# Two-layer decoder on one core: the order of TensorE's work inside an attention slot

## The chip, the cores and the metric

One Trainium2 chip, one NeuronCore of it. The metric is the device time of one execution in microseconds, lower is better. A program written by hand for each engine (TensorE, VectorE, ScalarE, GpSimd, SyncE), with all waits between them as semaphores set by hand.

## The reference

A decoder of two layers on x of 64 sequences by 64 positions by 128 features, with a context of the same shape, all float32. After each part stands a layer norm of input plus part.

```python
x = LN(x + attn0(x))            # 16 heads of 8, causal, ALiBi bias, one round
x = LN(x + mlstm(x, ctx, ctx))  # 8 heads, gates, stabilised parallel form
x = LN(x + ternary_ffn(x))      # quantised activations, ternary weights
x = LN(x + attn1(x))            # 16 heads, causal; three rounds: context goes back in as the query
x = LN(x + xattn1(x, ctx, ctx)) # 16 heads, keys and values from ctx, no mask
x = LN(x + moe(x))              # 8 experts, top 2, gated SiLU
```

A round of attention is `softmax(q k^T + mask) v` by head, over a sequence of 64 positions.

## The kernel before

The 4096 rows are 32 tiles of 128 rows (two sequences each), in 8 chunks of 4 tiles. The three attentions run in two segments of one software pipeline (`SEGMENTS`): segment 0 is attention 0 with 32 steps, and segment 1 is attention 1 with 96 steps (8 chunks by 3 rounds by 4 tiles, chunks in pairs called units, so that a unit has 24 steps), followed at once by the cross-attention with 32 steps. 160 steps in all. Between the segments stand the mLSTM and the ternary feed-forward; after segment 1 comes the mixture of experts.

A step `n` is one tile in one round, all 16 heads. It passes through the engines so:

1. TensorE, `score(n)` (line 690 on): where there is a mask, four bf16 matmuls write it into psS (line 698), and 16 small matmuls on 32 rows by 64 columns of the array add the scores (line 710). It waits for A["copied"] of step n-1, as psS holds one step.
2. ScalarE, `copied(n)` (line 1006): psS to sS, one of four buffers.
3. VectorE, `peak(n)` (line 1196): the maximum over the keys, by head.
4. GpSimd, `shift(n)` (line 542): subtracts it, in two halves.
5. TensorE, `turn(n)` (line 720): eight transposes into psT. It waits for A["prob"] of step n-1, as psT holds one step, and for the two halves of `shift(n)`.
6. ScalarE, `exps(n)` (line 1011): the exponential of psT into PT, one of three buffers; it sets A["prob"].
7. TensorE, `mix(n)` (lines 735 and 741): 32 matmuls with the values and 16 that give the sums, each counted as the trace counts them, into psV. It waits for A["prob"] of n and A["ctx_done"] of n-1.
8. VectorE, `context(n)` (lines 1202 and 1203): reciprocal of the sums and product, into q; A["ctx_done"].

A float32 matmul call appears in the trace as two records, a transpose as one (so 16 score records a step are 8 calls, 32 value records are 16, and 16 of sums are 8).

Each engine has a loop `attention(seg)` over slots `n`, written by hand, with these bodies:

```python
TensorE: score(n); turn(n - 2); mix(n - 3); items
ScalarE: copied(n); exps(n - 2); items
VectorE: peak(n); context(n - 3); items
GpSimd:  shift(n); items
```

LAG_T is 2 and LAG_M is 3. The items are the work of whole chunks, spread over slots by `items_of()`: x (transposes of a chunk, line 644), ctx (the same for the context), k and q (one matmul on 512 columns, line 678), v (32 small matmul records, line 653) and out (the output projection, line 686), all through one bank, psX. An item on TensorE waits until the item before has left psX (A["mix_free"]). ScalarE empties x (line 981), ctx (983), in attention 1 and the cross-attention k (997, four copies with a key mask) and q (1000), and v (994) except in attention 1, where VectorE does it (1186). VectorE empties k and q of attention 0 (1176; ScalarE then spreads k, line 976) and out (1164), which it follows with the moments and, in segment 1, with the normalising of the next x (1153). The bias product is a small one, once.

In segment 0 a chunk has four slots: x; k and ctx; v and q; out. In attention 1 a unit of 24 slots has out twice and x, k, v, q twice (in the last unit once); the cross-attention has x; k; v and q; out in four slots. The first slots of a segment and `hi` to `hi + 2`, where it drains, lack some of the parts.

Of the kernel before, what the change touches and what calls it, by code (L numbers as in the profile page):

```python
# [60 lines left out]
def need(eng, sem, value):  # L61

    if isinstance(value, int) and value <= 0:
        return
    eng.wait_ge(sem, value)
# [69 lines left out]
LAG_T, LAG_M = 2, 3  # L135
# [64 lines left out]
def items_at(seg, n):  # L200

    return [(ph, g) for ph, g in ITEMS[n] if (g < NCH) == (seg == 0)]
# [20 lines left out]
def decoder(nc, x_in, ctx_in, c32, c16, attn_w, ml_w, ffn_w, ffn_t, ffn_s, moe_c, moe_g, moe_w12, moe_w3, xg, yg, out):  # L223
# [3 lines left out]
    with ExitStack() as stack:  # L227
# [411 lines left out]
        def _(pe):  # L639
# [17 lines left out]
            def item(ph, gc):  # L657

                si, c = divmod(gc, NCH)
                st, wt, u = STAGES[si], wts[si], gc % 2  # L660
                need(pe, A["mix_free"], MIX[ph, gc])
                if (ph, gc) == ("out", NCH - 1):
                    pe.wait_ge(M["mix_free"], NP_)
                if ph == "x":
                    if st.first:
                        pe.wait_ge(A[f"x_in{u}"], 32 * (c // 2 + 1))
                    else:
                        pe.wait_ge(A["x_norm"], gc - NCH + 1)
                    mm = turn_chunk(xs[:, u, :])
                elif ph == "ctx":  # L670
                    pe.wait_ge(A[f"x_in{u}"], 32 * (c // 2 + 1))
                    mm = turn_chunk(ctx_raw[u])
                elif ph in ("k", "q"):
                    if (ph, gc) == ("k", 0):
                        pe.wait_ge(w_scaled, 1)
                    w = W_K if ph == "k" else W_Q
                    src = ctx_of(c) if st.kv_ctx and ph == "k" else xT[:, u, :]
                    mm = pe.matmul(psX[:, :], wt[:, w:w + P], src, start=True, stop=True)  # L678
                elif ph == "bias":
                    mm = pe.matmul(psX[:, 0:P], wt[:, W_VC:W_VC + P], wt[:, W_O:W_O + P], start=True, stop=True)  # L680
                elif ph == "v":
                    mm = values(ctx_of(c) if st.kv_ctx else xT[:, u, :], wt[:, W_V:W_V + P])
                else:
                    pe.wait_ge(A["ctx_done"], LAST[gc] + 1)
                    for t in range(TPC):
                        mm = pe.matmul(psX[:, t * P:(t + 1) * P], q[:, gc % HELD, t * P:(t + 1) * P], wt[:, W_O:W_O + P],
                                       start=True, stop=True)
                mm.then_inc(A["mix_full"], 1)

            def score(n):  # L690
                si, c, r, t = STEPS[n]
                st, gc = STAGES[si], si * NCH + c
                w = gc % HELD
                need(pe, A["copied"], n)
                if st.mask is not None:
                    m = cmask[:, P + SEQ * st.mask:P + SEQ * (st.mask + 1)]
                    for i in range(ROWS):
                        pe.matmul(psS[:, i * CW:i * CW + 256].rearrange("p (a k) -> p a k", a=4), cmask[:, 0:P],  # L698
                                  spread(m.unsqueeze(1), [P, 4, SEQ]), start=True, stop=False, skip_group_check=True)
                if r:  # L700
                    pe.wait_ge(A["ctx_done"], n - 2 * TPC + 1)
                elif t == 0:
                    pe.wait_ge(A["mix_free"], MIX["q", gc] + 1)
                    if st.first:
                        pe.wait_ge(A["k_up"], gc + 1)
                for b in range(2):
                    o = t * P + b * SEQ
                    for i in range(ROWS):
                        rows = slice(32 * i, 32 * i + 32)
                        mm = pe.matmul(psS[b * SEQ:(b + 1) * SEQ, i * CW:i * CW + 256].rearrange("p (a k) -> p a k", a=4),  # L710
                                       q[rows, w, o:o + SEQ], kbd[rows, w, :, o:o + SEQ], start=st.mask is None, stop=True,
                                       skip_group_check=True, tile_position=(32 * i, SEQ * b))
                mm.then_inc(A["score"], 1)

            def turn(n):
                need(pe, A["prob"], n)
                for j in range(8):
                    if j % 4 == 0:
                        pe.wait_ge(A["shifted"], 2 * n + 1 + j // 4)
                    mm = pe.transpose(psT[:, j * P:(j + 1) * P], sS[:, n % 4, j * P:(j + 1) * P], ident)  # L720
                mm.then_inc(A["turned"], 1)

            def mix(n):

                si, c, r, t = STEPS[n]
                gc = si * NCH + c
                pe.wait_ge(A["prob"], n + 1)
                need(pe, A["ctx_done"], n)
                if r == 0 and t == 0:
                    pe.wait_ge(A["mix_free"], MIX["v", gc] + 1)  # L730
                for b in range(2):
                    for o in range(2):
                        for i in range(ROWS):
                            j = 2 * i + o
                            pe.matmul(psV[32 * i:32 * (i + 1), b * SEQ:(b + 1) * SEQ], vbd[:, gc % HELD, 2 * t + b, j, :],  # L735
                                      PT[:, n % 3, j * P + b * SEQ:j * P + (b + 1) * SEQ], start=o == 0, stop=o == 1,
                                      tile_position=(0, 32 * i), skip_group_check=True)
                for o in range(2):
                    for i in range(ROWS):
                        j = 2 * i + o  # L740
                        mm = pe.matmul(psV[32 * i:32 * (i + 1), P:2 * P], cst[:, C_ROW + 32 * o:C_ROW + 32 * (o + 1)],  # L741
                                       PT[:, n % 3, j * P:(j + 1) * P], start=o == 0, stop=o == 1,
                                       tile_position=(0, 32 * i), skip_group_check=True)
                mm.then_inc(A["ctx_full"], 1)

            def attention(seg, extra=()):
                lo, hi = SEGMENTS[seg]
                for ph, gc in FIRST_ITEMS[lo]:
                    item(ph, gc)
                for n in range(lo, hi + LAG_M):  # L750
                    if n < hi:
                        score(n)
                    if lo <= n - LAG_T < hi:
                        turn(n - LAG_T)
                    if lo <= n - LAG_M < hi:
                        mix(n - LAG_M)
                    for ph, gc in items_at(seg, n):
                        if ph != "out" or gc != NCH - 1:
                            item(ph, gc)
                    for ph in (ML_AT.get(n, ()) if seg == 0 else ()):  # L760
                        ml_prepare(0, 0, ph)
                    for ph, gc in items_at(seg, n):
                        if ph == "out" and gc == NCH - 1:
                            item(ph, gc)

            def ml_prepare(c, u, ph):
# [24 lines left out]
                mm.then_inc(M["mix_full"], 1)  # L791

            attention(0)


# [82 lines left out]

            over_chunks(pe, None, (0, 0), lambda: ff_turn(0, 0), ff_body)
            attention(1)  # L880

            def g_turn(c, u):
# [767 lines left out]
```

## Time and profile before

| | us |
|---|---|
| median of 3 runs | 1307.24 |
| lowest, highest | 1301.4, 1319.81 |
| the profiled execution: its own time | 1308.44 |
| its span | 1306.5 |
| TensorE matmuls busy | 1068.8 (82%) |
| VectorE busy | 810.3 (62%) |
| GpSimd busy | 645.7 (49%) |
| ScalarE busy | 581.2 (44%) |

Busy times are sums over the records of one engine, as shares of the span. TensorE's weight loads are counted apart, as they run beside its matmuls. The slots lie between some 20 and 180 us (segment 0) and some 490 and 1000 us (segment 1).

### The profile page before, as it was taken

The numbers are of one execution on the slowest core, as the hardware profiler recorded it, in microseconds if no ns is written. First come the engines' busy times: TensorE is split into PE (matmuls) and PEld (weight loads), VectorE is DVE, ScalarE is ACT, GpSimd is POOL, SyncE is SP. The second block draws the span as 40 slices with busy tenths as digits, with TensorE's granted clock in tenths as the row PEclk, the third lists the DMA queues.
The fourth block names the chain that finished last, engine by engine and source line by source line (L and its number), as shares of the span: only waits on it lengthen the run. The fifth ranks groups of instructions, "written<-read, shape, count | busy, mean of one in ns | idle before, by whom it ended". The sixth has DMA issues, their size and how long they took to land.

```text
span 1306.5 us, 39001 instructions
## 1 busy us (share of the span) xinstructions
PE 1068.8 (82%) x16055; PEld 746.8 (57%) x16055; DVE 810.3 (62%) x2157; ACT 581.2 (44%) x832; POOL 645.7 (49%) x602
## 2 busy tenths in 40 slices
PE   5889879989895459999999999988886442999990
PEld 3556655555553335676676666655555441888870
DVE  2556575676656755777787787775666553554545
ACT  4565642332221016666656656666662000444433
POOL 5455440334333625566566565654543775344443
PEclk9999988887868559999999999998997555999995
DMA  5010002232211000000000000000002111222217
GB/s 185 18 35 19 14 7 95 92 111 74 86 68 69 0 1 3 3 4 3 3 3 3 3 3 3 3 3 2 3 3 87 46 51 49 58 60 57 57 36 193
DMA packets 49237, 52.59 MB, mean 40 GB/s; under 512 B 6564, under 2 KB 36773, under 8 KB 48822
## 3 DMA queue, kind: packets, MB, share of 16 engines
q1 hardware_dynamic: 35240, 24.05, 6.6%
q10 hardware_dynamic: 9504, 17.58, 3.5%
q0 software_dynamic: 4320, 8.47, 2.0%
q8 instruction: 131, 2.15, 0.7%
q14 instruction: 42, 0.34, 0.1%
HBM read 19.85 MB, written 28.58 MB: 37 GB/s over the span
## 4 chain that ended last, share of the span: by engine, by line
PE 55%; DVE 23%; ACT 9%; issue 5%; POOL 5%; DMA 2%; SPq 0%; ACTq 0%; DVEq 0%; POOLq 0%
PE psT L720 7%; PE psS L928 7%; PE psS L710 5%; PE psX L678 4%; PE psV L735 4%; DVE small L1196 4%; PE psV L942 4%; PE psS L698 3%; ACT sS L1006 3%; PE psV L741 3%; DVE rec L1202 3%; DVE stats L1129 2%; PE psT L820 2%; POOL sS L542 2%; ACT kbd L997 2%
## 5 line engine op out<-in xcount | busy, mean ns | idle before, releaser
L542 POOL TENSOR_TENSOR sS<-sS,small 128x512 f32<-128x512 f32 x320 | 327.0, 1043 | 299.1 <-DVE small L1196 299.0
L1196 DVE TENSOR_REDUCE small<-sS 128x16 f32<-128x1024 f32 x160 | 195.0, 1219 | 185.7 <-ACT sS L1006 175.8
L1006 ACT COPY sS<-psS 128x1024 f32<-128x1024 f32 x160 | 162.1, 1013 | 163.9 <-PE psS L710 163.1
L720 PE MATMUL psT<-cst,sS 128*128 128x128 f32 x1280 | 177.5, 282 | 0.1
L720 PEld LDWEIGHTS psT<-cst,sS 128*128 128x128 f32 x1280 | 139.9, 143 | 62.2 <-issue 61.9
L1011 ACT ACTIVATE PT<-psT 128x1024 f32<-128x1024 f32 x160 | 164.6, 1029 | 6.4 <-PE psT L720 6.3
L1202 DVE RECIPROCAL rec<-psV 128x128 f32<-128x128 f32 x160 | 151.9, 949 | 5.7 <-PE psV L741 5.5
L631 POOL DMA_INDIRECT yg<-kbd x71 | 68.9, 970 | 105.7 <-DVE kbd L1498 101.3
L710 PE MATMUL psS<-kbd,q 32*64 32x256 f32 x2560 | 113.3, 411 | 0.0
L735 PE MATMUL psV<-PT,vbd 128*32 128x64 f32 x5120 | 105.1, 223 | 3.4 <-DVE q L1203 3.1
L741 PE MATMUL psV<-PT,cst 128*32 128x128 f32 x2560 | 100.2, 274 | 0.0
L735 PEld LDWEIGHTS psV<-PT,vbd 128*32 128x32 f32 x5120 | 79.7, 110 | 30.8 <-issue 30.6
L928 PE MATMUL psS<-vbd,kbd 128*128 x284 | 96.4, 462 | 0.5 <-DVE kbd L1485 0.5
L579 POOL TENSOR_TENSOR small<-small,cst 128x32 f32<-128x32 f32 x8 | 43.3, 5416 | 83.4 <-DVE small L1310 83.4
L698 PE MATMUL psS<-cmask 128*128 128x256 bf16 x512 | 79.2, 278 | 0.1
L617 POOL DMA_INDIRECT xg<-kbd,vm x64 | 63.6, 993 | 28.4 <-issue 28.4
L1491 DVE TENSOR_TENSOR kbd<-kbd,psS 128x342 f32<-128x342 f32 x71 | 36.3, 511 | 64.6 <-PE psS L928 64.6
L678 PE MATMUL psX<-xT,wts 128*128 128x512 f32 x80 | 52.0, 736 | 29.7 <-ACT vbd L994 24.2
L1098 ACT COPY kbd<-psT 114x384 f32<-114x384 f32 x71 | 34.0, 478 | 78.8 <-PE psT L935 78.8
L942 PEld LDWEIGHTS psV<-w,kbd 114*128 114x128 f32 x426 | 58.5, 191 | 15.6 <-issue 1.9
L741 PEld LDWEIGHTS psV<-PT,cst 128*32 128x32 f32 x2560 | 65.5, 110 | 0.0
L1054 ACT ACTIVATE sS<-psT 128x512 f32<-128x512 f32 x32 | 19.1, 597 | 101.8 <-PE psT L820 101.7
(199 smaller groups left out, 1778.6 us busy)
## 6 DMA issues: line engine op xcount, KB each, us to landing
xg<-filler ACTq DMA_DIRECT2D x66, 260.0 KB, 2.4
kbd<-xg SPq DMA_DIRECT2D x71, 65.0 KB
vbd<-in_w_e SPq DMA_DIRECT2D x1, 2736.0 KB, 9.5
xs<-in_x SPq DMA_DIRECT2D x8, 256.0 KB, 3.2
vm<-in_ctx SPq DMA_DIRECT2D x8, 256.0 KB, 3.7
mkbd<-ctxT SPq DMA_DIRECT2D x64, 32.0 KB, 2.0
ctxT<-yg SPq DMA_DIRECT2D x8, 256.0 KB, 4.0
sS<-yg SPq DMA_DIRECT2D x8, 256.0 KB, 5.0
```

Source lines behind the costliest of these rows:

```text
L542: g.tensor_tensor(p, p, spread(rmax[n % 3][:, 8 * h:8 * h + 8].unsqueeze(2), [P, 8, SEQ]), ALU.subtract).then_inc(A["shifted"], 1)
L698: pe.matmul(psS[:, i * CW:i * CW + 256].rearrange("p (a k) -> p a k", a=4), cmask[:, 0:P], spread(m.unsqueeze(1), [P, 4, SEQ]), start=True ...
L710: mm = pe.matmul(psS[b * SEQ:(b + 1) * SEQ, i * CW:i * CW + 256].rearrange("p (a k) -> p a k", a=4), q[rows, w, o:o + SEQ], kbd[rows, w, : ...
L720: mm = pe.transpose(psT[:, j * P:(j + 1) * P], sS[:, n % 4, j * P:(j + 1) * P], ident)
L735: pe.matmul(psV[32 * i:32 * (i + 1), b * SEQ:(b + 1) * SEQ], vbd[:, gc % HELD, 2 * t + b, j, :], PT[:, n % 3, j * P + b * SEQ:j * P + (b + ...
L741: mm = pe.matmul(psV[32 * i:32 * (i + 1), P:2 * P], cst[:, C_ROW + 32 * o:C_ROW + 32 * (o + 1)], PT[:, n % 3, j * P:(j + 1) * P], start=o ...
L928: pe.matmul(pair[b % 2][:, h * CW:h * CW + HID], xTb[b % 2], w12[:, bass.ds(e * (2 * HID) + h * HID, HID)], start=True, stop=True).then_in ...
L942: mm = pe.matmul(psV[:, 0:P], hidT[b % 2][0:HC, p * P:(p + 1) * P], w3[:, bass.ds(e * (3 * P) + p * P, P)], start=p == 0, stop=p == 2)
L1006: act.copy(sS[:, n % 4, :].rearrange("p (i k) -> p i k", i=ROWS), sS_bank[:, :, 0:256]).then_inc(A["copied"], 1)
L1011: act.activation(PT[:, n % 3, :], psT[:, :], ACT.Exp).then_inc(A["prob"], 1)
L1196: dve.tensor_reduce(rmax[n % 3], sS[:, n % 4, :].rearrange("p (h k) -> p h k", h=16), AX.X, ALU.max).then_inc(A["peak"], 1)
L1202: a_chain.link(dve.reciprocal(rec[:, n % 2, :], psV[:, P:2 * P]))
```

## The change

In TensorE's slot the transposes of the step two back are issued first, then mask and scores of the new step, then values and sums of the step three back, then the items. Nothing else is touched: the loops of ScalarE, VectorE, GpSimd and SyncE, the semaphores and what each wait counts are as before.

```diff
                 for n in range(lo, hi + LAG_M):
+                    if lo <= n - LAG_T < hi:
+                        turn(n - LAG_T)
                     if n < hi:
                         score(n)
-                    if lo <= n - LAG_T < hi:
-                        turn(n - LAG_T)
                     if lo <= n - LAG_M < hi:
                         mix(n - LAG_M)
                     for ph, gc in items_at(seg, n):
```

## Rows read from the trace of the kernel before

**Rows 1.** The page's first part: busy us, share of the span, instructions.

```profile
PE 1068.8 (82%) x16055; PEld 746.8 (57%) x16055; DVE 810.3 (62%) x2157; ACT 581.2 (44%) x832; POOL 645.7 (49%) x602
```

**Rows 2.** Windows, score matmuls (L710) alone: stretch, us, busy (x), PEclk, DMA, GB/s.

```profile
61.11:163.73 102.62, 13.74 (x320) 4.66 (x320) 1.00 0.08 22
519.54:785.68 266.14, 50.18 (x1168) 16.98 (x1168) 1.00 0.01 3
789.87:831.53 41.66, 8.94 (x209) 3.02 (x209) 1.00 0.01 3
```

**Rows 3.** Waits of TensorE: us in total, times, longest.

```profile
PE psX L678 <- ACT vbd L994: 24.2, 15, 1.8
```

**Rows 4.** Timeline, a bare slot: start us, us, engine, line, tiles.

```profile
615.65 0.69 PE L710 MATMUL psS<-kbd,q 32*64 32x256 f32 x16
616.27 0.86 PEld L720 LDWEIGHTS psT<-cst,sS 128*128 128x128 f32 x8 [0.39 <-issue]
616.27 1.09 PE L720 MATMUL psT<-cst,sS 128*128 128x128 f32 x8
...
616.45 1.01 ACT L1006 COPY sS<-psS 128x1024 f32<-128x1024 f32 x1 [0.43 <-PE psS L710]
...
617.29 0.65 PE L735 MATMUL psV<-PT,vbd 128*32 128x64 f32 x32
617.40 1.02 ACT L1011 ACTIVATE PT<-psT 128x1024 f32<-128x1024 f32 x1
...
618.32 0.61 PE L698 MATMUL psS<-cmask 128*128 128x256 bf16 x4
...
618.79 2.04 POOL L542 TENSOR_TENSOR sS<-sS,small 128x512 f32<-128x512 f32 x2 [1.31 <-DVE small L1196]
...
618.86 0.69 PE L710 MATMUL psS<-kbd,q 32*64 32x256 f32 x16
```

**Rows 5.** Timeline of ScalarE around a k item.

```profile
606.54 2.79 ACT L997 ACTIVATE kbd<-psX,wts,cst 128x512 f32<-128x512 f32 x4 [1.11 <-PE psX L678]
...
609.21 1.02 ACT L1006 COPY sS<-psS 128x1024 f32<-128x1024 f32 x1
...
610.10 1.05 ACT L1011 ACTIVATE PT<-psT 128x1024 f32<-128x1024 f32 x1
```

**Rows 6.** Timeline, first stage, VectorE ahead of the ctx item.

```profile
66.64 1.22 DVE L1196 TENSOR_REDUCE small<-sS 128x16 f32<-128x1024 f32 x1 [0.95 <-POOL sS L542]
...
69.70 0.66 PE L644 MATMUL psX<-cst,vm 128*128 128x128 f32 x4 [1.12 <-DVE kd L1176]
```

**Rows 7.** Timeline, first stage, ScalarE ahead of the q item.

```profile
70.20 0.60 PE L698 MATMUL psS<-cmask 128*128 128x256 bf16 x4
...
73.52 1.03 ACT L1011 ACTIVATE PT<-psT 128x1024 f32<-128x1024 f32 x1
...
74.62 1.28 ACT L994 COPY vbd<-psX 64x256 f32<-64x256 f32 x4
...
75.96 1.12 PE L678 MATMUL psX<-xT,wts 128*128 128x512 f32 x2 [1.37 <-ACT vbd L994]
```

**Rows 8.** Timeline, last stage, out slot to the x item.

```profile
852.40 1.22 DVE L1196 TENSOR_REDUCE small<-sS 128x16 f32<-128x1024 f32 x1 [2.57 <-ACT sS L1006]
...
858.18 0.63 PE L644 MATMUL psX<-cst,xs 128*128 128x128 f32 x4 [1.14 <-DVE xs L1153]
```

**Rows 9.** Timeline: a mask behind a wait; scores at the lower clock.

```profile
23.69 0.91 PE L698 MATMUL psS<-cmask 128*128 128x256 bf16 x4
...
889.32 1.15 PE L710 MATMUL psS<-kbd,q 32*64 32x256 f32 x16
```

**Rows 10.** Windows, TensorE: stretch, us, busy (x), PEclk, DMA share, GB/s.

```profile
115.00:120.00 5.00, 3.63 (x51) 1.00 0.08 23
886.00:890.00 4.00, 2.41 (x18) 0.74 0.00 0
300.00:305.00 5.00, 4.41 (x49) 0.84 0.33 98
```

## The prediction

> **What bounds the kernel now.** I read the page first, then TensorE's waits, then stretches, then instructions in order of time. TensorE's matmuls are busy for 82% of the span [rows 1]. Three stretches hold the attention slots that the change touches (160 slots). I call a slot one pass of `for n` on TensorE; its parts are mask, scores, transposes ("turn"), values and sums ("mix"), then items. In the middle stage TensorE has hardly any gap: 13 slots without items take 41.66 us, 3.20 us each (209 score matmuls, 16 a slot, one more at the end), and 73 slots with and without items take 266.14 us [rows 2]. The longest of its waits in the slots is an item's, for ScalarE's copy of values (24.2 us over the whole span) [rows 3]; the transposes have no wait of any length for the exponential before them. So in a bare slot the sum of TensorE's own work is the bound and ScalarE, VectorE and GpSimd run beside it.
>
> Where the spare time lies is to be seen in one bare slot [rows 4]. Scores start at 615.65, transposes at 616.27 (0.62 later), values at 617.29 (1.02), the next mask at 618.31 (1.02), the next scores at 618.86 (0.54). ScalarE copies the scores from 616.45 (0.80 after their start) and starts the exponential of the step two back at 617.40, 0.11 after the last transpose is through; it takes 1.02 and ends at 618.42. The next transposes start 0.62 behind the scores of 618.86, at 619.48. They need that exponential gone, since psT is single: 1.06 us are spare.
>
> **The change.** It adds, removes and resizes nothing: TensorE still has 3.20 us of work in a bare masked slot. The items stay last, no DMA is issued from TensorE, and no other queue is touched. But the three other engines keep their order, and ScalarE's is: copy scores of step n, then exponential of step n-2. Now the transposes of n-2 come first, yet their exponential stands on ScalarE behind a copy that waits for scores issued after mask and transposes. The next thing on TensorE, the transposes of n-1, waits for that exponential. This is a closed circle through TensorE and ScalarE, and its length from rows is:
> - transposes 1.02, mask 0.54 [rows 4];
> - start of scores to start of the copy 0.80, which I take as 0.79 (it is that in most slots) [rows 4];
> - copy to exponential, both inputs being there: 0.89, from the one place where ScalarE was late, 609.21 to 610.10 [rows 5];
> - exponential 1.05 [rows 5], and 0.06 until TensorE starts, as from the end of ScalarE's value copy, 74.62 + 1.28 = 75.90, to the matmul at 75.96 [rows 7].
>
> Sum 4.35 us against 3.20 of work. Values and sums (1.02) lie inside the circle's ScalarE part (0.79 + 0.89 + 1.05 + 0.06 = 2.79 after the scores' start, against 0.62 for scores and 1.02 for mix), so TensorE then stands idle for 2.79 - 0.62 - 1.02 = 1.15 us in a bare slot. Without a mask (last stage) the circle is 3.81 and the work 2.66, the same 1.15. What was spare before and is not late after: the subtraction of the peaks. Copy, reduction (1.22 [rows 6]) and two subtractions (2.04 [rows 4]) end some 5 us after the scores, and their transposes come two slots later, nearly 8 us after. The mask needs only the copy of the slot before.
>
> Items hide part of the 1.15, and this I go through by stage. In the slot of [rows 4] nothing hides it.
>
> Middle stage, 96 slots. By the item table 57 are bare: 57 x 1.15 = 65.6. One has only the small bias product, some 0.3: +0.8. Three are the ramp, 0. 35 carry x, k, v, q or out, 7 each. Of the 73 slots of [rows 2], 42 are bare (42 x 3.205 = 134.6), so 31 with items took 131.5, 4.24 on average. After the change out, x, k and q (1 us or less, after 3.20) fit into 4.35. The slot after a k item is longer: ScalarE's four keyed copies, 2.79 us from 606.54 [rows 5], now start at about 4.4 in their slot, end 2.8 into the next, where the copy of scores wanted to begin at 2.35, so that slot (v) is 4.81. Mean over the 31: (24 x 4.35 + 7 x 4.81)/31 = 4.45, +0.21; 35 x 0.21 = 7.4. Together 73.8.
>
> First stage, 32 slots. A chunk has four slots, 20.5 us for four (102.62 us for 20 slots [rows 2]). The slot with x has x's transposes (about 0.49) on top of 3.20: 3.69 now, then 4.35, +0.66. The slot with k and ctx is held by VectorE: reduction at 66.64, then reciprocal, product, k's sum, then ctx's transposes at 69.70 [rows 6]. The reduction follows the copy, which starts 2.35 into the slot and not 1.33: so all of this is 1.02 later, +1.03 with rounding. The slot with v and q is held by ScalarE: exponential 73.52, values 74.62, then q's matmul at 75.96 [rows 7]. The slot began with the mask at 70.20 [rows 7], so the exponential ended 4.35 into it and would end at about 4.61: +0.25. Out: 4.19 to 4.35, +0.16. Sum 2.10 a chunk, 7 chunks 14.7, and three bare slots at the end 3.5: 18.2.
>
> Last stage, 32 slots. Out and the next x are one chain over two slots through VectorE: reduction at 852.40 in the slot of out, then reciprocal, sum, moments, normalising, then x's transposes at 858.18 [rows 8]. The reduction stands behind a copy that is 1.02 later in the slot: +1.02. The k slot is held by TensorE's work and stays at 3.84. The v and q slot has ScalarE's keyed copies running into it, which hold copy and exponential already now; +0.06. 1.08 a chunk, 7 chunks 7.6, and the three nearly bare slots at the end 2.6: 10.2.
>
> Total 73.8 + 18.2 + 10.2 = 102.2 us. The profiled execution took 1308.4 (span 1306.5), 1.2 over the median of three, 1307.24. 1308.4 + 102.2 = 1410.6, and I say 1411; from the median it would be 1409.
>
> Bounds of what no row shows. New seams on the circle: transposes into mask, and whatever comes last into the first transposes. If a seam is worth less than its present neighbours', at most 0.15 is saved a slot: in front of the transposes the weight loads idle 0.39 now [rows 4], of which most is the scores' own tail. Upward, the four matmuls of a mask that had waited took 0.91 [rows 9] and not 0.60 or 0.61 [rows 4], 0.30 more. I take 0, as neither x's nor q's matmuls show a slower start behind a wait. The circle sets about 106 slots: -16 to +32 us. The end of each stage drains without copies, so that there a microsecond or so may come back: no more than -3.
>
> TensorE's clock. Between 115 and 120 us the engine was busy for 3.63 of 5 us (73%) at granted clock 1.00, and of 886 to 890 it was busy 2.41 of 4 (60%) at 0.74 [rows 10]. The new bare slot is busy for 3.20 of 4.35, 74%: I take the upper level (2.4 GHz) for it and nothing for the clock, and as a bound +15 us for more such falls in the last stage. The Trainium skill, in TensorE: Matmul & The Clock Gate, section "A second HAM failure mode: psum-queue depth-cycling", speaks against that: short idle times between groups of matmuls, when they recur in each round of a PSUM ring, were enough to make the clock swing between its levels. The first row above is against it, the second for it. By the page's rule the sum would be that of the first rival.
>
> **The rivals.**
> 1. The clock swings. Each round now has an idle stretch between the same two groups, in some 106 slots. At the lower level (1.2 GHz) scores took 1.15 [rows 9] and not 0.69 [rows 4], so that scores to copy is 0.79 + 0.46 = 1.25. With transposes at 2.04 and mask at 1.08, twice as long, the circle is 6.37, 2.0 more. From 300 to 305 us, in a stage with shorter matmul groups, 0.84 was granted [rows 10], 32% of the time at the lower level; that of 150 slots is 48, less some that items fill, 45: +90 on the forecast, 1501. For: 0.74 and 0.84 in [rows 10]. Against: the first stage, 73% busy at 1.00 there, and that a lower clock itself makes TensorE busier. This is the result of the page's rule above.
> 2. The circle doesn't close: 1308, no change. The exponential would run at once when its transposes are through. Then the transposes would need 1.02 + 0.11 + 1.02 + 0.06 = 2.2, less than 3.20. Its price is zero, and it holds from the point where ScalarE takes the exponential ahead of the copy. Against: line 1011 stands behind line 1006 in one queue, and in [rows 4] the copy goes first.
> 3. The seams decide, faster. Between scores and transposes the weight loads of 0.39 us stand exposed ahead of the first transpose [rows 4], and the change splits just that pair; were all of it saved in 156 slots, and were the circle shorter than the work, it would be 61 us: 1247. It decides only from a circle under 3.20 - 0.39 = 2.81, and mine is 4.35.
>
> **How the numbers follow.** Forecast 0.80; rival 1 0.12; rival 2 0.05; rival 3 0.03. The range takes the circle's bounds and the clock's: 1411 - 16 - 3 = 1392 and 1411 + 32 = 1443; I widen it to 1388 and 1452, for items whose delays I followed and for a small part of rival 1. What a measurement of this kernel can tell from no change is about 2%, 26 us. Slower by over that: forecast and rival 1, 0.92; within: rival 2, 0.05; faster: rival 3, 0.03.
>
> **What the profile will show.** Right: a new wait of TensorE's at the transposes (line 720), released by ScalarE's exponential, 100 to 130 us in total over some 110 times, about 1.15 each; bare slots at 4.35 in the middle stage and 3.81 in the last; copy and exponential on ScalarE back to back at 0.89; TensorE's share falling from 82% to about 76%; all else in the stages without slots unchanged. Wrong: bare slots that stay at 3.20 (rival 2) or shrink (rival 3); a granted clock well under 1.00 in the middle stage (rival 1); or a slot after k that isn't longer than the bare ones.

## The result and the profile after

The changed kernel takes 1408.09 us (median of 4, 1393.65 to 1408.98) against 1304.32 us before (median of 4 on the same chip): ratio 1.0788, 95% interval 1.0707 to 1.087. On another chip it was 1398.96 against 1308.82, ratio 1.0688 (1.0652 to 1.0723). It is slower by 7 to 8%, some 90 to 104 us.

The profiled execution of after took 1393.65 us, the fastest of them, with a span of 1391.8. In the page's first part, TensorE is busy for the same time as in [rows 1] to within 5 us, over a longer span:

```profile
PE 1064.0 (76%) x16055; PEld 755.2 (54%) x16055; DVE 812.4 (58%) x2157; ACT 574.1 (41%) x832; POOL 647.0 (46%) x602
```

No work was added, so the 85.3 us between the spans are idle time of TensorE, and its waits name it. A wait that [rows 3]'s view did not have stands at its head (us in total, times, longest us):

```profile
PE psT L720 <- ACT PT L1011: 77.6, 86, 1.1
...
PE psX L678 <- ACT vbd L994: 21.4, 13, 1.8
PE psX L644 <- DVE xs L1153: 16.3, 14, 2.1
PE psX L644 <- DVE kd L1176: 14.8, 7, 2.1
```

The timeline of a bare slot shows how it comes about, to be held against [rows 4]:

```profile
705.05 1.03 ACT L1011 ACTIVATE PT<-psT 128x1024 f32<-128x1024 f32 x1
...
706.13 1.09 PE L720 MATMUL psT<-cst,sS 128*128 128x128 f32 x8
...
707.06 0.60 PE L698 MATMUL psS<-cmask 128*128 128x256 bf16 x4
...
707.59 0.69 PE L710 MATMUL psS<-kbd,q 32*64 32x256 f32 x16
...
708.21 0.65 PE L735 MATMUL psV<-PT,vbd 128*32 128x64 f32 x32
...
708.38 1.01 ACT L1006 COPY sS<-psS 128x1024 f32<-128x1024 f32 x1 [2.31 <-PE psS L710]
...
709.29 1.03 ACT L1011 ACTIVATE PT<-psT 128x1024 f32<-128x1024 f32 x1
...
710.38 1.09 PE L720 MATMUL psT<-cst,sS 128*128 128x128 f32 x8 [1.08 <-ACT PT L1011]
```

The transposes start at 706.13, the moment the exponential before them is through. Their own exponential could start at about 707.3, but ScalarE sits 2.31 us idle until the scores are there and copies them from 708.38, and so it starts at 709.29. The next transposes come at 710.38, after 1.08 us in which TensorE has nothing to do. Round the circle: 1.46 from transposes to scores, 0.79 to the copy, 0.91 to the exponential, 1.09 to the transposes, 4.25 us. Once the pipeline has filled, every bare slot of attention 1 is 4.25 now and was 3.20. A slot with an out, x, k or q item is 4.25 too: the item falls into the idle time.

By stage (windows of TensorE: stretch, us, busy (x), PEclk, DMA share, GB/s). Before:

```profile
20.00:173.30 153.30, 134.14 (x2557) 0.99 0.09 27
173.30:489.60 316.30, 243.71 (x1959) 0.77 0.17 62
489.60:835.30 345.70, 339.52 (x7515) 1.00 0.01 3
```

After:

```profile
20.00:191.90 171.90, 139.20 (x2566) 0.96 0.09 24
191.90:499.70 307.80, 237.86 (x1953) 0.79 0.18 63
499.70:912.50 412.80, 340.16 (x7526) 1.00 0.01 3
```

The lines after the first are cut at the scores of the same steps. The middle stage (last line) has grown by 67.1 us, its busy time and its granted clock are as before. The first has grown by 18, from the first score to the last. The line between them holds the mLSTM and the feed-forward, which the change doesn't touch: it is 8.5 us shorter, at a granted clock of 0.79 and not 0.77. The last stage, not shown, went from 147.7 to 154.9 us between its first and last scores. What follows it took 323.6 us before and takes 324.4.

### The profile page after: what moved, and what is told of

The parts are those of the page before. It is cut to its first block, busy times and chain, and to the rows that moved or that the text cites. A ratio compares the mean times of both kernels' runs of the same rounds, so it can differ in the third digit from the quotient of the medians.

```text
span 1391.8 us, 39001 instructions
## 1 busy us (share of the span) xinstructions
PE 1064.0 (76%) x16055; PEld 755.2 (54%) x16055; DVE 812.4 (58%) x2157; ACT 574.1 (41%) x832; POOL 647.0 (46%) x602
## 4 chain that ended last, share of the span: by engine, by line
PE 54%; DVE 17%; ACT 14%; issue 10%; DMA 2%; POOL 2%; SPq 0%; ACTq 0%; DVEq 0%; POOLq 0%
PE psT L720 10%; ACT PT L1011 7%; PE psS L710 6%; PE psS L928 6%; PE psS L698 4%; PE psX L678 3%; PE psV L942 3%; ACT sS L1006 3%; ACT kbd L997 2%; DVE small L1196 2%; PE psT L820 2%; PE psT L815 2%; PE psV L735 2%; DVE stats L1129 2%; PE psT L935 2%
## 5 line engine op out<-in xcount | busy, mean ns | idle before, releaser
L720 PE MATMUL psT<-cst,sS 128*128 128x128 f32 x1280 | 179.5, 285 | 78.0 <-ACT PT L1011 77.6
L720 PEld LDWEIGHTS psT<-cst,sS 128*128 128x128 f32 x1280 | 144.9, 145 | 128.4 <-ACT PT L1011 120.1
L710 PE MATMUL psS<-kbd,q 32*64 32x256 f32 x2560 | 112.5, 409 | 0.0
L942 PE MATMUL psV<-w,kbd 114*128 x426 | 59.2, 275 | 1.4 <-ACT kbd L1098 1.4
```

Source lines behind the costliest of these rows:

```text
L942: mm = pe.matmul(psV[:, 0:P], hidT[b % 2][0:HC, p * P:(p + 1) * P], w3[:, bass.ds(e * (3 * P) + p * P, P)], start=p == 0, stop=p == 2)
```

## The experiments

All kernels below were timed beside the kernel before. "Circle" is the time in which a slot's transposes, through other engines, release the next ones.

**1. ScalarE's order turned round as well.** Exponential of n-2, then the copy of n:

```diff
-                    if n < hi:
-                        copied(n)
                     if lo <= n - LAG_T < hi:
                         exps(n - LAG_T)
+                    if n < hi:
+                        copied(n)
```

> The changed kernel, with ScalarE's loop also turned round: exponential of step n-2 ahead of the copy of step n. Theory (circle through ScalarE's order): the exponential starts 0.1 us behind its transposes, the circle falls from 4.25 to about 2.2 us, TensorE's work is the bound again, bare masked slots of 3.10 to 3.20 us, the wait of the transposes for the exponential goes to nearly 0. VectorE's reduction still starts 1.0 us later in the slot, so the k and ctx slot of the first stage and the x slot of the last keep their +1.0, 14 of them: 1308 to 1322 us in all. Rival (the new order costs TensorE itself time, by its seams, weight loads or the clock): near 1400 us, bare slots above 4 us.

1341.18 us (ratio 1.0258, 1.0184 to 1.0332). The transposes' wait for the exponential is gone, and so are about two thirds of the loss: what costs is the pairing of the two loops. But 1341 is 20 us above what I expected. Bare slots alternate between 3.10 and 3.78 us, and a wait has come up that was 3.1 us before (waits of TensorE):

```profile
PE psV L735 <- DVE q L1203: 38.4, 61, 1.8
```

Its timeline in such a slot:

```profile
602.97 0.69 PE L710 MATMUL psS<-kbd,q 32*64 32x256 f32 x16
...
603.77 1.01 ACT L1006 COPY sS<-psS 128x1024 f32<-128x1024 f32 x1
603.83 0.29 DVE L1203 TENSOR_TENSOR q<-psV,rec 128x128 f32<-128x128 f32 x1
...
604.27 0.66 PE L735 MATMUL psV<-PT,vbd 128*32 128x64 f32 x32 [0.61 <-DVE q L1203]
...
604.81 1.22 DVE L1196 TENSOR_REDUCE small<-sS 128x16 f32<-128x1024 f32 x1 [0.69 <-ACT sS L1006]
...
605.29 1.09 PE L720 MATMUL psT<-cst,sS 128*128 128x128 f32 x8
605.95 0.95 DVE L1202 RECIPROCAL rec<-psV 128x128 f32<-128x128 f32 x1
...
606.75 0.69 PE L710 MATMUL psS<-kbd,q 32*64 32x256 f32 x16
606.93 0.29 DVE L1203 TENSOR_TENSOR q<-psV,rec 128x128 f32<-128x128 f32 x1
```

The values follow the scores directly, and they wait for the product of the step before, which stands on VectorE behind the reduction of the scores of the slot before. Scores, copy, reduction, reciprocal, product and the values of the next slot start 0.80, 1.04, 1.14, 0.98 and 0.44 us after one another (the 0.44 from 603.83 to 604.27), 4.40 in all. From those values to the scores of the slot after it is 2.48 (604.27 to 606.75). So this circle closes over two slots: 4.40 + 2.48 = 6.88 us, which is 3.10 + 3.78, or 3.44 a slot. It is a second circle, of the same make, that the longer first one had hidden.

**2. ScalarE's order turned round alone, TensorE as before.**

> The kernel before, with only ScalarE's loop turned round (exponential ahead of the copy), TensorE as before. Theory (the two engines' orders must match): the copy of the scores now stands behind the exponential of transposes that TensorE issues after the scores; the next mask waits for the copy. From the start of scores: 0.62 + 1.13 to the exponential, 0.95 to the copy, 1.01 + 0.06, mask 0.54 = 4.31 us a bare slot, and the reduction starts 1.9 us later; about 1415 us. Rival (it is the transposes' place on TensorE that costs, not the pairing): no change, 1307 us.

1441.23 us (1.1028, 1.0966 to 1.109). Bare slots are 4.27, expected 4.31: mask and scores now wait for a copy that stands behind an exponential (waits of TensorE; the kernel before has no such line):

```profile
PE psS L698 <- ACT sS L1006: 45.5, 64, 1.2
```

Either loop turned alone costs 90 to 134 us, and both together 34. The sum was expected 26 us lower. The last stage alone grew by 31 us from first to last score. Values wait for products there too, but only 7.9 of their 36.6 us of such waits fall into it; the granted clock there is 0.87, and 0.95 in the kernel before. How much of the 31 us is the clock is not shown.

**3. The mask taken off the circle.** The four mask matmuls go ahead of the transposes:

```diff
                 for n in range(lo, hi + LAG_M):
+                    if n < hi:
+                        masked(n)
                     if lo <= n - LAG_T < hi:
                         turn(n - LAG_T)
                     if n < hi:
                         score(n)
```

> The changed kernel with the mask matmuls alone moved ahead of the transposes (mask, transposes, scores, values and sums). Theory: the mask leaves the circle, which becomes about 3.78 us instead of 4.25 in masked slots; x slots gain as much, slots with k, q or out only some 0.06 to 0.1, the last stage nothing: about 40 us less than the changed kernel, 1365 to 1370 us. Rival (idle time comes from a fixed start cost behind each wait, or from the clock): 1400 to 1408, as the work on TensorE is the same.

1357.12 us (1.0364, 1.0296 to 1.0432), 8 to 13 us under what I expected, and bare slots of 3.81 us. With the same matmuls and the same exponential, the mask's place alone gives back 0.44 us a bare slot and some 50 us against 1408 (42 against 1399). A fixed price of a wait, or the clock, would have left it.

**4. Values and sums put on the circle.** Order on TensorE: `turn`, `mix`, `score`.

> The changed kernel with values and sums put ahead of mask and scores (transposes, values and sums, mask, scores). Theory: their 1.02 us enter the circle: bare masked slots of about 5.3 us, last stage 4.85; some 140 us more than the changed kernel, 1545 to 1560. Rival (only the mere presence of a wait ahead of the transposes costs): as the changed kernel, 1408.

1688.15 us (1.2912, 1.2818 to 1.3005), some 130 to 140 us more than I expected. The direction is the circle's, the size isn't: most bare slots are 6.8 to 7.2 us in attention 1, not 5.3. Two things add to it. Values wait for products (43.6 us in 82 places), so that at the full clock a slot is 5.96. And the clock falls (windows of TensorE, a stretch of attention 1):

```profile
600.00:1100.00 500.00, 350.20 (x6105) 0.85 0.01 2
```

The transposes with the wait before them, in two slots of this kernel:

```profile
802.67 1.09 PE L720 MATMUL psT<-cst,sS 128*128 128x128 f32 x8 [1.04 <-ACT PT L1011]
...
808.76 1.91 PE L720 MATMUL psT<-cst,sS 128*128 128x128 f32 x8 [2.10 <-ACT PT L1011]
```

Here they take 1.09 as ever after 1.04 us of idle time, and after 2.10 they run at the lower level (1.2 GHz) and take 1.91. Every bare slot has the 2.10, but not each has the lower level: in the slots at 732.73, 889.74 and 1046.76 the transposes took 1.09 behind it. This is my first rival, in a kernel in which TensorE waits twice as long a slot as in the changed one.

**5 and 6. A ScalarE copy of 128x512 more in each slot,** between copy and exponential, once in the kernel before and once in the changed one (its output is used by nothing):

```diff
                     if n < hi:
                         copied(n)
+                    if n < hi:
+                        if n >= lo + 3:
+                            act.wait_ge(A["prob"], n - 2)
+                            act.copy(tmp2[:, :], cst[:, 0:CW])
```

> The kernel before, plus one ScalarE copy of 128x512 (about 0.55 us) in each slot between the copy of the scores and the exponential. Theory (1.06 us are spare there before the change): bare slots stay at 3.20; only the slots that ScalarE's value copies hold (v and q, 7 in the first stage and 7 in the last) grow by 0.55, so +8 us, 1315. Rival (no spare time, ScalarE is already near the path): 0.55 in each of 150 slots, +80 us.

> The changed kernel with the same ScalarE copy of 128x512 in each slot between the copy of the scores and the exponential. Theory (ScalarE's part of the slot is on the circle): bare slots 4.25 + 0.55 = 4.80, in all some 110 to 130 slots +0.55, so +60 to +72 us on the changed kernel, 1465 to 1480. Rival (the loss lies on TensorE, in seams or clock, and ScalarE has room): +8 as in the kernel before, about 1416.

In the kernel before, the extra copy cost 11 us (1319.98; 1.0077, 1.0038 to 1.0116; expected 8), with bare slots still at 3.20. In the changed kernel it cost 60.6 (1459.54 against 1398.96, timed together), with bare slots of 4.76, 0.51 longer, as the copy moves the exponential by 0.52. Two lines of the second (timeline):

```profile
706.90 0.62 ACT L1023 COPY tmp<-cst 128x512 f32<-128x512 f32 x1
707.42 1.03 ACT L1011 ACTIVATE PT<-psT 128x1024 f32<-128x1024 f32 x1
```

The same half microsecond on an engine that is busy for some 40% of the span costs nothing in a bare slot of one order and nearly all of itself in the other.

**7. The changed kernel again.**

> The changed kernel itself once more, for its spread and for a second profile. One execution of it took 1393.65 us and the others about 1408. If the 14 us are the granted clock in the stages without slots (mLSTM), a profile near 1408 shows bare slots of 4.25 us all the same, and the stretch from the end of the first stage's slots to the first slot of attention 1 longer than 291 us by some 10 us, with a granted clock under 0.78. If they lie in the slots, those are longer than 4.25.

1398.96 us, 1395.2 to 1407.72, and a second profile with a span of 1405.8, cut at the same steps:

```profile
20.00:194.90 174.90, 142.11 (x2565) 0.93 0.08 23
194.90:514.60 319.70, 248.65 (x1950) 0.75 0.17 61
514.60:926.40 411.80, 339.59 (x7525) 1.00 0.01 3
```

Attention 1 is the same to 1 us, with bare slots of 4.25. The 14 us between the two profiles are in the mLSTM's stretch (307.8 and 319.7, at 0.79 and 0.75), as expected, and in the first stage (3 us). In the profiles of experiments 1 to 6, none of which touches that stretch, it took 308.6 to 318.1 us. So a profile of one execution may be off by this much in stages that nothing touched.

**8 and 9. VectorE's `context` of n-4 ahead of `peak(n)`,** once with ScalarE's order turned in the changed kernel, once in the kernel before:

```diff
+                    if lo <= n - LAG_M - 1 < hi:
+                        context(n - LAG_M - 1)
                     if n < hi:
                         peak(n)
-                    if lo <= n - LAG_M < hi:
+                    if n == hi + LAG_M - 1:
                         context(n - LAG_M)
```

> The changed kernel with ScalarE's order turned round (exponential ahead of copy) and VectorE's too: reciprocal and product of the step four back, ahead of the reduction of the new step. Theory (with the exponential first, the remaining loss is a second circle, through VectorE: scores, copy, reduction, reciprocal, product, values): the wait of the values for the product, 38 us before this, falls to under 5, the bare slots that alternate between 3.10 and 3.78 us are all 3.10, the k and ctx slots fall from 6.80 to about 5.6. As TensorE's work in a bare slot is 0.10 shorter in this order, the whole comes out below the kernel before: 1285 to 1300 us against 1307. Rival (the 3.78 slots are held by GpSimd's subtractions, which end 6.65 us into a step whose transposes come at 6.2): the slots stay at 3.4 on average and the time at 1335.

> The kernel before with VectorE's order alone turned in the same way (reciprocal and product of the step four back, then the reduction). Theory: no circle through VectorE binds the kernel before, bare slots stay at 3.20; only the k and ctx slots of the first stage, in which reciprocal and product stand between the reduction and the k sum, fall from 5.93 to about 4.7, and x slots of the last by some 0.3: 1295 to 1300 us. So of what the kernel with all three orders turned gains over the one before, this part is to be taken off. Rival: 1307, no change.

1429.74 us (1.0923, 1.0863 to 1.0983) and 1388.39 us (1.0615, 1.0565 to 1.0664). Both expected times were missed by over 80 us. In a slot without items this edit changes nothing: reduction and product take turns on VectorE either way, and the 3.10 and 3.78 us stayed. What it moved are the items, which now stand ahead of the product of their slot. An out item with its moments keeps the product back by 3 us, and the values with it (timeline of the ninth kernel):

```profile
698.46 0.69 DVE L1164 TENSOR_TENSOR xres<-psX,xres 128x512 f32<-128x512 f32 x1 [0.87 <-PE psX L686]
700.66 0.95 DVE L1202 RECIPROCAL rec<-psV 128x128 f32<-128x128 f32 x1
...
702.08 0.65 PE L735 MATMUL psV<-PT,vbd 128*32 128x64 f32 x32 [1.65 <-DVE q L1203]
```

In all such waits are 76.4 us in it, and they were 3.1. The k and ctx slot did get shorter: in the ninth kernel from 5.93 to 5.59 and not to 4.7, in the eighth from 6.80 to 5.61, as expected.

**10. The second circle opened:** the first experiment's kernel with `context(n - 3)` ahead of `peak(n)` in the same slot.

> The changed kernel with ScalarE's exponential ahead of the copy, and on VectorE reciprocal and product of the step three back ahead of the reduction of the new step, in the same slot. (The kernel with all orders turned, run before, left VectorE's sequence as it was, reduction and product in turn, and only moved the items between them; so it didn't test the circle.) Theory: the alternation of 3.10 and 3.78 us in bare slots comes from values that wait for a product behind a reduction; with the product first that wait, 38 us in 61 places, goes to under 5, and the reduction, 1.1 us later, brings GpSimd's subtractions to the transposes late: waits of the transposes for GpSimd appear, bare slots of 3.5 to 3.9 us, 1345 to 1370 us. Rival (the wait for the product has nothing to do with the reduction ahead of it): it stays at some 38 us, bare slots at 3.44 on average, 1341 us.

1349.11 us (1.0281, 1.022 to 1.0342). The values' wait for the product fell from 38.4 to 2.2 us, so it was the reduction ahead of it. In its place the transposes wait for GpSimd, whose subtractions come behind the later reduction (waits of TensorE):

```profile
PE psT L720 <- POOL sS L542: 25.2, 59, 1.2
...
PE psV L735 <- DVE q L1203: 2.2, 2, 1.5
```

Bare slots alternate again, mostly between 3.22 and 4.17 us and in the last run of them between 3.61 and 3.77: 7.39 and 7.38 for two slots, where the first experiment had 6.88. Slots with items are shorter in return, such as the v slot of attention 1 with 4.3 and not 5.5. The time is level with the first experiment's. I found no order that beats the one before.

## Why the prediction came out near the measured time, and where its steps were off

1. **The circle through TensorE and ScalarE: shown.** Experiment 1 turns the other side as well and opens it (3.10 and 3.78 us, held by the second circle), and 2 turns the other side alone and closes a circle of its own (4.27 against 3.20). Experiment 3 takes work off the circle (3.81 against 4.25) and 6 puts work on it (4.76). These last three are within 0.05 us of what I expected. Of the 1.06 us that I called spare before, experiment 5 shows about half, as it filled no more.
2. **Its length: 4.25, forecast 4.35.** The term that was too large is transposes and mask, 1.46 to the scores and not 1.56: the new seam from transposes to mask is 0.93 where the one to the values was 1.02. My bound for a cheaper seam (0.15) held it. Copy to exponential to transposes was 2.00, as forecast. In attention 1 this makes 67.1 us, forecast 73.8. The slot after a k item is 4.74, forecast 4.81. One reading was off without harm: the transposes of a step come 7.0 us after its scores (703.34 to 710.38) and not nearly 8, and its subtractions were through after 5.2.
3. **The first stage: 18 us, forecast 18.2, but put together otherwise.** The x and out slots are 4.25, the k and ctx slot is 6.80 where I had 6.96, and v and q's is 6.59, even a little shorter than before (6.73), where I had 6.98. At the full clock the exponential there ends 4.41 us into the slot (143.47 to 147.88), where I had 4.61, and ScalarE's copy of the values starts 0.18 us sooner behind it than before. Together the four slots add 1.35 us a chunk, forecast 2.10. Against that stood what I had put at nothing there, the clock: four of six k and ctx slots in the first profile were 7.29 to 8.15. After a wait of 2.14 us (1.12 in the kernel before) the transposes ran at the lower level:

```profile
72.69 0.76 PE L644 MATMUL psX<-cst,vm 128*128 128x128 f32 x4 [2.14 <-DVE kd L1176]
73.24 1.91 PE L720 MATMUL psT<-cst,sS 128*128 128x128 f32 x8
...
74.95 1.06 PE L698 MATMUL psS<-cmask 128*128 128x256 bf16 x4
```

The longer chain through VectorE had been priced (1.02), its effect on the clock hadn't. That the two errors nearly cancel is luck.
4. **The last stage: 7.2 us, forecast 10.2.** Bare slots are 3.81 as forecast. Out and x slot together went from 8.17 to 9.05, 0.88 more where I had 1.02, and the v and q slot stayed at 7.03. The kernel before had slots at the lower clock in four of its chunks there, the changed one in three, which takes another 1.5 us or so off the difference.
5. **The wait in the profile:** 77.6 us in 86 places, where I had 100 to 130 in 110. I had counted a full wait also in slots with items, but there the item's work takes up part or all of it, as in the slot with out that ends at 706.13, which shows no wait of the matmuls.
6. **The first rival (clock) didn't come in attention 1:** granted 1.00 over 412.8 us with 340.16 busy. It came in experiment 4, at 0.85, once each bare slot had 2.1 us of idle time in one piece. So the Trainium skill, TensorE: Matmul & The Clock Gate, section "A second HAM failure mode: psum-queue depth-cycling", which has idle times that recur with each PSUM round bring the clock to swing, describes experiment 4 and not the changed kernel's bare slots with 1.08 us each.
7. **The second rival** fell with the bare slots; **the third** had a grain of truth in the cheaper seam (3.10 us of work a bare slot in experiment 1, not 3.20), and as said it decides only where no circle binds.
8. **From spans to medians:** the difference of the two profiled spans was 85.3 us, and between the medians 103.8 on one chip and 90.1 on the other. The slots themselves lost 92.2 us in the first profile (67.1, 17.9 and 7.2) and 95.0 in the second (66.1, 21.5 and 7.4), against 102.2 forecast. The mLSTM's stretch was 8.5 us shorter than before in the first profile and 3.4 longer in the second (319.7 against 316.3), at another granted clock. So part of the nearness of 1408 to 1411 is luck: 7 to 10 us of the forecast loss in the slots didn't come, and in the second profile the longer mLSTM stretch gave back 3.4 of them.

## What to carry to other kernels

When two engines pass buffers to each other in a software pipeline, the order of the parts in one engine's loop is only good or bad together with the order in the other's: follow each single buffer round (who releases it, what stands ahead of the releaser in its queue, what that waits for) and add up the circle. Divide it by the number of slots that it spans, as the second circle here closes only after two; the slot is then the longest circle or the most work, whichever is more. A spare microsecond on an engine that doesn't bind may be all that holds a circle off. Opening the binding circle shows the next one, so work out the second and third before hoping for the work bound; and before testing a turned loop, write out its sequence over two slots, as it may be the same one shifted.

## What the runs showed of the hardware that was not expected

- TensorE's clock: with idle times of 1.04 to 1.08 us in a slot it stayed at its upper level; after some of 2.10 (experiment 4) and 2.14 (changed kernel) the eight transposes took 1.91 us instead of 1.09. Not every such wait did it: in the changed kernel two of six k and ctx slots stayed at 6.80 with the same wait of 2.14.
- What a group of matmuls costs depends on the group behind it: from the start of eight transposes to the bf16 mask it is 0.93 us (706.13 to 707.06), to the float32 values on 32 columns 1.02 [rows 4].
